# Mamba-2 layer on one core: the first loads of the output projection issued in another order

## The chip, the cores and the metric

The kernel runs on one core of one Trainium2 chip. The metric is the device time of one execution in microseconds (us); lower is better.

## The reference

The layer takes x of 2 sequences x 512 tokens x 512 channels in float32 and returns `x + mamba2(layernorm(x)) + ffn(layernorm(x))`. What matters here is the end of the Mamba-2 branch:

```python
xg = scan_out * silu(gate)                         # [2, 512, 8192]
xr = xg.reshape(b, L, G, INTER // G)               # 8 groups of 1024 channels
xr = xr * rsqrt(mean(xr * xr, axis=-1) + EPS)      # RMS norm within a group
normed = xr.reshape(b, L, INTER) * norm_weight
return normed @ out_proj_w.T                       # [8192] -> [512] per token
```

The sum `x + ffn(...)` has been computed earlier and is added to this projection.

## The kernel before

The program has four stages, each a block with one instruction stream per engine; semaphores order them. Stages one to three do the layernorm, the feed-forward part, the input projection, the convolution and the scan. They leave two arrays in device memory: `gated` (64 tiles of 128 channels x 1024 tokens, the xg above) and `x_plus_ffn` (1024 tokens x 512). Stage four, the output projection, is the one that the change touches; it begins near 1239 us of the profiled span.

**The work of stage four.** The 64 channel tiles form 8 groups (RG) of 8 tiles (KG), and the 1024 tokens form 8 chunks of 128 (TC), the first four of batch 0 and the last four of batch 1 (NC = 4). A step n = 8j + c takes chunk c of group j, so there are 64 steps. Every float32 product is made of three matmuls on values split in a high and a low part (`mm3`, lines 60 to 62), so a step is 8 tiles x 3 = 24 matmuls of 128x512 into one of four PSUM banks (`out_bank`, OB = 4).

**Per step, by engine.**
- ScalarE writes `g_hi` (line 1188) and the squares `g_sq` (line 1190), and in steps n = 3 to 10 one tile `o_hi` of the weights of group 1 (line 1171; later groups follow in the same way, AHEAD = 3 steps after a group begins). In steps with n % 4 == 1, from n = 5 on, it takes a square root for the RMS norm (`root`, line 1176).
- VectorE writes `g_lo` (line 1281), adds the squares up (lines 1212 to 1215), and writes the low part of the weight tile (line 1261). After every fourth step it folds the sums (lines 1221, 1224). In step 5 it also makes the mean of the first four chunks (`mean`, lines 1233 to 1236), the inverse root (`inverse`, lines 1243 to 1246) and the first `finish`: `acc = out_bank * rms + acc` (line 1255). From there on it finishes step n - 5 in step n (BEHIND = 5).
- TensorE, ahead of step n, waits for `g_lo` of n and for `finish` of n - 4, because the four banks are reused. In the middle of some steps it multiplies the folded sums (`total`, line 1310).

**What is loaded, and by which line.** All loads go out from SyncE's queue in program order; a wait in that stream holds back everything behind it. Steps 0 and 1 read chunks that were loaded in stage three. Steps 2 and 3 read `g_raw[:, 0]`, chunks 2 and 3 of batch 0 (line 1129, 1 MB, semaphore `g_loaded[0]`). Steps 4 to 7 read `g_raw[:, 1]`, all of batch 1 (2 MB, semaphore `g_loaded[1]`). `weights(1, 0)` and `weights(1, 1)` load the two halves of group 1's weights, 1 MB each (line 1111), and first wait on SyncE until the half that they overwrite has been read:

```python
sp.wait_ge(s4["o_lo"], at4(j * KG + (HALF * half - HALF - 1)))
```

For `weights(1, 0)` that is the fourth low part of group 0's weights, for `weights(1, 1)` the eighth. `acc` (2 MB) is loaded with `x_plus_ffn`, and its first reader is `finish(0)`, which alone waits for it:

```python
if n == 0:
    dve.wait_ge(acc_loaded, 16)
```

ScalarE in step 3 waits for `weights(1, 0)` ahead of its first `o_hi`, and in step 4, behind that, for `g_loaded[1]`. Behind the first group of loads stands `group(1, 1)` (line 1122), which loads batch 0 of group 1 for step 8.

Of the kernel before, what the change touches and what calls it, by code (L numbers as in the profile page):

```python
# [28 lines left out]
SEQ = 512  # L29
# [35 lines left out]
def layer_kernel(nc, x, w_pairs, w_dt, params, dt_bias, a_log, norm_w, w_out,  # L65
# [6 lines left out]
    with ExitStack() as top:  # L72
# [3 lines left out]
        def sem(name):  # L76
            return sems.enter_context(nc.semaphore(name))
# [35 lines left out]
        def at4(n):  # L113

            return n + (1 + LEND)
# [949 lines left out]
        with ExitStack() as four:  # L1065
# [3 lines left out]
            g_raw = sb("g_raw", [P, BATCH, KG, SEQ])  # L1069
# [15 lines left out]
            g_loaded = [sem(f"g_loaded{b}") for b in range(BATCH)]  # L1085
# [20 lines left out]
            @block.sync  # L1106
            def _(sp):
                def weights(j, half):

                    sp.wait_ge(s4["o_lo"], at4(j * KG + (HALF * half - HALF - 1)))  # L1110
                    sp.dma_start(o_half[half], w_out[bass.ds(j, 1), :, half * HALF:(half + 1) * HALF].rearrange("a p k n -> (a p) k n")).then_inc(o_loaded[half], 16)  # L1111

                def group(j, k):
                    more = not isinstance(j, int) or j + 1 < RG
                    if not more:
                        for b in range(BATCH):
                            sp.wait_ge(gated_stored[b], 16 * TILES)
                    for b in range(BATCH):

                        sp.wait_ge(s4["lo"], at4(j * TC + (NC * b - NC - 1)))  # L1120
                        sp.wait_ge(s4["sq"], at4(j * TC + (NC * b - NC - 1)))
                        sp.dma_start(g_raw[:, b], gated_dram[bass.ds(j * KG, KG), :, bass.ts(b, SEQ)].rearrange("k p n -> p k n")).then_inc(g_loaded[b], 16)
                        if more:
                            weights(j + 1, b)

                def first_group():

                    src = gated_dram[0:KG].rearrange("k p n -> p k n")
                    sp.dma_start(g_raw[:, 0, :, 2 * CH:], src[:, :, 2 * CH:SEQ]).then_inc(g_loaded[0], 16)
                    sp.dma_start(acc[:], ffn_dram.rearrange("(c p) d -> p c d", p=P)).then_inc(acc_loaded, 16)  # L1130
                    weights(1, 0)
                    sp.dma_start(g_raw[:, 1], src[:, :, SEQ:]).then_inc(g_loaded[1], 16)
                    weights(1, 1)

                first_group()
                for j in range(1, RG):
                    group(j, j % 2)
                for c in range(TC):
                    sp.wait_ge(s4["added"], at4((RG - 1) * TC + c))
                    sp.dma_start(out.rearrange("(c p) d -> p c d", p=P)[:, c], acc[:, c]).then_inc(out_stored, 16)  # L1140
                sp.wait_ge(out_stored, 16 * TC)
# [242 lines left out]
```

## Time and profile before

| what | value |
|---|---|
| three runs | 1604.47, 1606.0, 1605.83 us (median 1605.83) |
| profiled execution, its own time | 1604.24 us |
| its span | 1602.5 us |
| TensorE busy | 1581.2 us, 99% of the span |
| VectorE, ScalarE, GpSimd busy | 1164.3, 1195.3, 823.7 us |
| granted TensorE clock, mean | 0.997 of full |
| loads of `g_raw`, `acc` and `w_out` at the start of stage four | six issues of 1 or 2 MB between 1239.3 and 1253.1 us |

The span is that of the engines' work in one profiled execution; the execution's own time is 1.74 us more. All times in the rows below are from the start of that span. TensorE is PE in the rows, its weight loads PEld, VectorE DVE, ScalarE ACT, GpSimd POOL, and SyncE's DMA queue SPq.

### The profile page before, as it was taken

What the parts mean: (1) busy time and instruction counts of PE and PEld (TensorE: products, weight loads), DVE (VectorE), ACT (ScalarE), POOL (GpSimd) and SP (SyncE); (2) the same over time, 40 slices, a digit from 0 to 9 for tenths busy, and PEclk for the clock granted to TensorE, in tenths of its full rate; (3) what the DMA queues carried; (4) which work ended last, traced back from release to release, by engine and by line L of the source; (5) the groups of instructions that cost most, each with busy time, mean ns of one, the idle gap of its engine ahead of it and who ended that gap; (6) DMA issues with size and microseconds to landing.
All of it is one profiled execution on the core that took longest, in us unless ns stands there. A gap on an engine that the chain in (4) does not pass through costs nothing. (4 is left out here: it accounts for less than half of the span.)

```text
span 1602.5 us, 28361 instructions
## 1 busy us (share of the span) xinstructions
PE 1581.2 (99%) x10364; PEld 1339.7 (84%) x10364; DVE 1164.3 (73%) x1991; ACT 1195.3 (75%) x2300; POOL 823.7 (51%) x506
## 2 busy tenths in 40 slices
PE   8999999999999999999999999999998999999999
PEld 7788888888888888888888888888886788888887
DVE  6877667676776767667676766767677888888874
ACT  4575688888888888888888888888888544454441
POOL 2253377676767767676776767677677000000000
PEclk9999999999999999999999999999999999999999
DMA  3022345455464554546455454545546843344411
GB/s 128 27 92 67 120 158 188 175 162 201 150 205 153 186 176 166 197 153 200 155 184 179 161 202 152 204 152 183 180 158 232 303 157 118 128 153 158 158 53 53
DMA packets 125913, 253.40 MB, mean 158 GB/s; under 512 B 8784, under 2 KB 44752, under 8 KB 123600
## 3 DMA queue, kind: packets, MB, share of 16 engines
q1 hardware_dynamic: 125776, 251.59, 46.6%
q8 instruction: 84, 1.38, 0.3%
q14 instruction: 53, 0.43, 0.1%
HBM read 212.76 MB, written 38.80 MB: 157 GB/s over the span
## 5 line engine op out<-in xcount | busy, mean ns | idle before, releaser
L60 PE MATMUL bank<-x_hi,w_hi 128*128 128x512 f32 x1152 | 462.4, 401 | 0.0
L62 PE MATMUL bank<-x_hi,w_lo 128*128 128x512 f32 x1152 | 449.8, 390 | 0.0
L61 PE MATMUL bank<-x_lo,w_hi 128*128 128x512 f32 x1152 | 448.8, 390 | 0.0
L263 DVE SCALAR_TENSOR_TENSOR hs<-bank,par,hs 128x511 f32<-128x511 f32 (+2 forms) x384 | 287.1, 748 | 176.3 <-ACT hs L255 167.2
L889 ACT ACTIVATE em<-rows,cs_tok 128x128 f32<-128x128 f32 x1024 | 311.9, 388 | 3.3 <-DMA rows<-cs_rows 3.3
L1039 POOL TENSOR_TENSOR cg<-grow,c_ch 128x768 f32<-128x768 f32 x128 | 295.2, 2325 | 3.6 <-DMA grow<-cs_grow 3.6
L158 POOL TENSOR_TENSOR w_lo<-w_raw,w_hi 128x1024 fp32r<-128x1024 f32 x73 | 224.2, 3072 | 105.3 <-ACT w_hi L154 105.2
L62 PEld LDWEIGHTS bank<-x_hi,w_lo 128*128 128x128 f32 x1152 | 216.5, 188 | 46.4
L61 PEld LDWEIGHTS bank<-x_lo,w_hi 128*128 128x128 f32 x1152 | 217.2, 189 | 40.8 <-issue 0.5
L60 PEld LDWEIGHTS bank<-x_hi,w_hi 128*128 128x128 f32 x1152 | 217.1, 188 | 40.4 <-issue 0.5
L1030 POOL TENSOR_TENSOR xw<-xd,to_end 128x384 f32<-128x384 f32 x128 | 103.9, 832 | 258.3 <-DVE xd L957 258.3
L966 DVE TENSOR_TENSOR em<-em,cb 128x1024 f32<-128x1024 f32 x128 | 187.4, 1464 | 1.1 <-ACT em L895 1.1
L255 ACT ACTIVATE hs<-bank,par 128x512 f32<-128x512 f32 x128 | 98.7, 771 | 113.1 <-PE bank L62 113.1
L1188 ACT ACTIVATE g_hi<-g_raw 128x1024 fp32r<-128x1024 f32 x62 | 65.7, 1060 | 156.5 <-PE out_bank L62 149.6
L855 PE MATMUL bank<-em,xd 128*64 128x128 f32 x2048 | 180.5, 276 | 1.8 <-POOL cg L1039 1.8
L989 DVE SCALAR_TENSOR_TENSOR yg<-hs,par,bank 128x512 f32<-128x512 f32 x128 | 95.4, 747 | 117.4 <-PE bank L859 70.8
L1047 POOL TENSOR_TENSOR yg<-yg,gate 128x512 f32<-128x512 f32 x128 | 165.0, 1310 | 1.6 <-DVE yg L989 1.6
L859 PE MATMUL bank<-cg,prev 128*64 128x128 f32 x1536 | 149.3, 273 | 0.0
L855 PEld LDWEIGHTS bank<-em,xd 128*64 128x64 f32 x2048 | 121.6, 137 | 24.6 <-issue 24.6
L895 ACT ACTIVATE em<-em 128x1024 f32<-128x1024 f32 x128 | 134.9, 1054 | 0.0
L980 DVE SCALAR_TENSOR_TENSOR prev<-prev,whole,bank 128x64 f32<-128x64 f32 x512 | 115.3, 277 | 17.7 <-ACT prev L901 12.9
L1281 DVE TENSOR_TENSOR g_lo<-g_raw,g_hi 128x1024 fp32r<-128x1024 f32 x62 | 75.9, 1224 | 52.9 <-ACT g_hi L1188 51.8
(177 smaller groups left out, 2637.7 us busy)
## 6 DMA issues: line engine op xcount, KB each, us to landing
rows<-cs_rows SPq DMA_DIRECT2D x128, 512.0 KB, 5.3
grow<-cs_grow SPq DMA_DIRECT2D x128, 384.0 KB, 7.1
w_raw<-w_pairs SPq DMA_DIRECT2D x73, 512.0 KB, 4.9
gated<-yg SPq DMA_DIRECT2D x128, 256.0 KB, 6.2
g_raw<-gated SPq DMA_DIRECT2D x15, 2048.0 KB, 8.1
cb<-w_out SPq DMA_DIRECT2D x16, 1024.0 KB, 5.0
x_plus_ffn<-m_sb SPq DMA_DIRECT2D x8, 256.0 KB, 2.0
acc<-x_plus_ffn SPq DMA_DIRECT2D x1, 2048.0 KB, 10.5
```

The costliest lines, as they stand in the source:

```text
L60: pe.matmul(out, a_hi, b_hi, start=first, stop=False)
L61: pe.matmul(out, a_hi, b_lo, start=False, stop=False)
L62: return pe.matmul(out, a_lo, b_hi, start=False, stop=last)
L158: pool.tensor_tensor(w_lo[:, slot], w_raw[:], w_hi[:, slot].bitcast(F32), ALU.subtract).then_inc(ring["lo"], 1)
L263: dve.scalar_tensor_tensor(dst[:, back:], bank[:, 0:SEQ - back], now[:, TAPS - 1 - back:TAPS - back], dst[:, back:], ALU.mult, ALU.add).th ...
L855: last = pe.matmul(y_bank[b][bass.ts(h, HD), c], xd[:, b, c, bass.ts(h, HD)], em[:, b, h, c], start=True, stop=c == 0)
L859: last = pe.matmul(y_bank[b][bass.ts(h, HD), c], prev[:, b, c - 1, bass.ts(h, HD)], cg[:, b, h, c - 1], start=False, stop=True)
L889: act.activation(em[:, b, h, c], rows[:, b, h, bass.ts(c, CH)], ACT.Relu, scale=-1.0, bias=cs_at(t, b, c, h)).then_inc(s[DROPS[b]], 1)
L895: act.activation(em[:, b], em[:, b], ACT.Exp, scale=-1.0).then_inc(s["exp_done"], 1)
L966: dve.tensor_tensor(em[:, b].rearrange("p h c l -> p h (c l)"), em[:, b].rearrange("p h c l -> p h (c l)"), cb[:, b, q:q + 1].rearrange("p ...
L1039: pool.tensor_tensor(cg[:, b].rearrange("p h c l -> p h (c l)"), grow[:, b], c_ch[:, t % G, b:b + 1].rearrange("p b c l -> p b (c l)").to_ ...
L1047: pool.tensor_tensor(yg[:, b], yg[:, b], gate[:, t % 2, b], ALU.mult).then_inc(s["gated"], 1)
```

## The change

Only the order of five DMA issues of SyncE changes. The load of batch 1's gated rows comes directly behind that of batch 0's, then the first half of the weights, and only then `acc`. Sizes, sources, destinations, semaphores and waits stay.

```diff
 src = gated_dram[0:KG].rearrange("k p n -> p k n")
 sp.dma_start(g_raw[:, 0, :, 2 * CH:], src[:, :, 2 * CH:SEQ]).then_inc(g_loaded[0], 16)
+sp.dma_start(g_raw[:, 1], src[:, :, SEQ:]).then_inc(g_loaded[1], 16)
+weights(1, 0)
 sp.dma_start(acc[:], ffn_dram.rearrange("(c p) d -> p c d", p=P)).then_inc(acc_loaded, 16)
-weights(1, 0)
-sp.dma_start(g_raw[:, 1], src[:, :, SEQ:]).then_inc(g_loaded[1], 16)
 weights(1, 1)
```

On SyncE's queue, at the start of stage four, the difference reads as follows (`cb` is the memory that the weights are loaded into, `b4_o_lo` the semaphore that counts low parts of weights; a row marked + or - is in the changed kernel or the one before alone).

```order
 L1106 UNCONDITIONAL_BRANCH [waits barrier_Pool_Activation_PE_DVE_SP_release]
 L1129 DMA g_raw<-gated 128x8x256
-L1130 DMA acc<-x_plus_ffn 128x8x512
-L1111 DMA cb<-w_out 128x2048 [waits b4_o_lo]
-L1132 DMA g_raw<-gated 128x8x512
+L1130 DMA g_raw<-gated 128x8x512
+L1111 DMA cb<-w_out 128x2048 [waits b4_o_lo]
+L1132 DMA acc<-x_plus_ffn 128x8x512
 L1111 DMA cb<-w_out 128x2048 [waits b4_o_lo]
 L1122 DMA g_raw<-gated 128x8x512 [waits b4_sq,b4_lo]
```

The 2 MB of gated rows have moved ahead of the first wait on `b4_o_lo`, and the 2 MB of `acc` behind it.

No other engine's stream changes. This is VectorE's in both kernels from `g_lo` of step 5 to the first `finish`, with what each instruction waits for.

```order
 L1281 TENSOR_TENSOR g_lo<-g_raw,g_hi 128x1024 [waits b4_hi]
 L1233 SCALAR_TENSOR_TENSOR picked<-sum_bank,own 128x16 [waits b4_added,b4_sum_full,ready4]
 L1235 TENSOR_REDUCE rms<-picked 128x4 [waits chain4]
 L1236 TENSOR_SCALAR rms<-rms 128x4 [waits chain4]
 L1212 TENSOR_TENSOR g_sq<-g_sq 128x512 [waits b4_sq]
 L1213 TENSOR_TENSOR g_sq<-g_sq 128x256 [waits chain4]
 L1215 TENSOR_TENSOR g_red<-g_sq 128x128 [waits b4_turned,chain4]
 L1261 SCALAR_TENSOR_TENSOR o_lo<-cb,nw_now,o_hi 128x512 [waits b4_o_hi]
 L1243 RECIPROCAL rms<-rms 128x4 [waits b4_root,b4_ms]
```

Three more small operations (lines 1244 to 1246) and then `finish(0)` follow, which waits for `acc_loaded`. Nothing in this stream has moved; what moves is when the two loads that it depends on land.

## Rows read from the trace of the kernel before

**Rows 1.** The page: busy us (share of the span) x instructions.
```profile
PE 1581.2 (99%) x10364; PEld 1339.7 (84%) x10364; DVE 1164.3 (73%) x1991; ACT 1195.3 (75%) x2300; POOL 823.7 (51%) x506
```

**Rows 2.** Windows of stage four: length, busy of each engine, PEclk, DMA share, GB/s.
```profile
1242.00:1247.00 5.00, 4.89 (x12) 3.86 (x13) 4.93 (x10) 2.78 (x4) 2.93 (x6) 0.50 1.03 367
1247.00:1266.60 19.60, 19.60 (x88) 16.00 (x86) 15.43 (x29) 10.83 (x13) 0.00 (x0) 1.00 0.97 371
1266.60:1268.80 2.20, 0.11 (x1) 0.00 (x0) 2.06 (x7) 2.20 (x4) 0.00 (x0) 1.00 0.00 0
1268.80:1599.30 330.50, 330.38 (x1470) 273.60 (x1470) 261.11 (x488) 149.17 (x181) 0.00 (x0) 1.00 0.37 127
```

**Rows 3.** Chain that ended last, in order of time: start, us, what.
```profile
1243.11 16.06 DMA g_raw<-gated
...
1267.95 0.76 DVE acc L1255
```

**Rows 4.** TensorE in order of time: start, us, what [idle before <-releaser].
```profile
1242.11 0.77 PE L60 MATMUL out_bank<-x_hi,g_hi 128*128 128x512 f32 x1 [6.20 <-DVE g_lo L1281]
...
1246.94 0.46 PE L62 MATMUL out_bank<-x_hi,g_lo 128*128 128x512 f32 x1
...
1255.19 0.39 PE L62 MATMUL out_bank<-x_hi,g_lo 128*128 128x512 f32 x1
...
1258.14 0.29 PE L1310 MATMUL sum_bank<-g_fold,same 128*128 128x16 f32 x2
...
1266.32 0.39 PE L62 MATMUL out_bank<-x_hi,g_lo 128*128 128x512 f32 x1
1268.85 0.47 PE L60 MATMUL out_bank<-x_hi,g_hi 128*128 128x512 f32 x1 [2.15 <-DVE acc L1255]
1269.16 0.39 PE L61 MATMUL out_bank<-x_lo,g_hi 128*128 128x512 f32 x1
```

**Rows 5.** DMA issues near 1239.7, 1242.7, 1243.1, 1245.5, 1253.1: last number us to landing.
```profile
g_raw<-gated SPq DMA_DIRECT2D x1, 1024.0 KB, 5.4
acc<-x_plus_ffn SPq DMA_DIRECT2D x1, 2048.0 KB, 10.5
cb<-w_out SPq DMA_DIRECT2D x1, 1024.0 KB, 10.0
g_raw<-gated SPq DMA_DIRECT2D x1, 2048.0 KB, 16.1
cb<-w_out SPq DMA_DIRECT2D x1, 1024.0 KB, 16.2
g_raw<-gated SPq DMA_DIRECT2D x1, 2048.0 KB, 13.9
```

**Rows 6.** SyncE's queue in order of time: start, us, what.
```profile
1239.31 0.37 SPq L1129 DMA_DIRECT2D g_raw<-gated  x1
1239.73 0.61 SPq L1130 DMA_DIRECT2D acc<-x_plus_ffn  x1
1242.73 0.34 SPq L1111 DMA_DIRECT2D cb<-w_out  x1
1245.47 3.77 SPq L1111 DMA_DIRECT2D cb<-w_out  x1
1253.11 0.36 SPq L1122 DMA_DIRECT2D g_raw<-gated  x1
```

**Rows 7.** ScalarE in order of time, steps 3 and 4.
```profile
1252.78 0.72 ACT L1171 ACTIVATE o_hi<-cb,nw_now 128x512 fp32r<-128x512 f32 x1 [2.33 <-DMA cb<-w_out]
1259.20 1.06 ACT L1188 ACTIVATE g_hi<-g_raw 128x1024 fp32r<-128x1024 f32 x1 [5.69 <-DMA g_raw<-gated]
```

**Rows 8.** VectorE in order of time, steps 3 to 6.
```profile
1255.86 0.75 DVE L1261 SCALAR_TENSOR_TENSOR o_lo<-cb,nw_now,o_hi 128x512 fp32r<-128x512 f32 x1
1260.29 1.23 DVE L1281 TENSOR_TENSOR g_lo<-g_raw,g_hi 128x1024 fp32r<-128x1024 f32 x1 [3.68 <-ACT g_hi L1188]
...
1271.80 0.74 DVE L1255 SCALAR_TENSOR_TENSOR acc<-out_bank,rms,acc 128x512 f32<-128x512 f32 x1
```

## Prediction

> **What bounds the kernel now.** I read the page first: TensorE is busy 99% of the span [rows 1]. So a change in loads can only give what TensorE spends idle, or at a low clock, in the stage that it touches. The windows of stage four show where that is [rows 2]. In 1242 to 1247 the engine works at a granted clock of 0.50, its 1.2 GHz level, after 6.20 us of idling [rows 4]; from 1247 on it has 1.00, 2.4 GHz. It then has no pause to 1266.6, is busy 0.11 of 2.20 us, and after that 330.38 of 330.50 us up to its last matmul. So stage four has one hole behind its start, and everything behind the hole is TensorE back to back: what the hole shrinks by, the end comes earlier by.
>
> What stands in the hole? Step 4's first matmul starts at 1268.85 and was released by VectorE's `acc`, that is by `finish(0)`, which must empty the PSUM bank that step 4 reuses [rows 4]. The chain of work says why `finish(0)` is that late [rows 3, 7, 8]: the 2 MB of batch 1's gated rows take 16.06 us, then come `g_hi` of step 4 at 1259.20, `g_lo` of step 4 at 1260.29, and VectorE's whole program up to `finish(0)` at 1267.95. ScalarE had stood 5.69 us for these rows [rows 7] and VectorE 3.68 us behind it [rows 8]. The late load doesn't hold step 4's own data back from TensorE (`g_lo` was there at 1261.5, five microseconds early); it delays the emptying of a bank, which VectorE's program puts behind the work of steps 4 and 5.
>
> **When the loads land.** Issue time plus time to landing [rows 5, 6]: batch 0's rows 1239.31 + 5.4 = 1244.7; `acc` 1239.73 + 10.5 = 1250.2; first weights 1242.73 + 10.0 = 1252.7; batch 1's rows 1243.11 + 16.1 = 1259.2; second weights 1245.47 + 16.2 = 1261.7; the next group's rows 1253.11 + 13.9 = 1267.0. They land in the order of issue, and the DMA engines are full (0.97 to 1.03 [rows 2]). So the queue is the resource: each load lands when those ahead of it are through. Per landing, the 2 MB take 5.5 us (`acc`), 6.5 us (batch 1's rows) and 5.3 us (the next group's), the 1 MB of weights 2.5 us.
>
> **The change, part by part.**
>
> Batch 1's rows, second instead of fourth. They are issued at about 1239.73, where `acc` was, and land at 1244.7 + 5.5 to 6.5 = 1250.2 to 1251.2, at least 8 us earlier.
>
> The first weights stay third, their wait is the same, and 4 MB in all have then gone through as before: 1252.7, or 1253.7 if the gated rows keep their 6.5 us. ScalarE waits for them ahead of `g_hi` of step 4, so they are what is late next. `o_hi` takes 0.72 us and `g_hi` 1.06 [rows 7], so `g_hi` of step 4 is ready at 1254.6 to 1255.6.
>
> VectorE's next gap. Its `o_lo` of step 3 started at 1255.86 [rows 8] behind steps 0 to 3, none of which change. It takes 0.75 us, and the idle time behind it goes, so `g_lo` of step 4 starts at 1256.61 instead of 1260.29: 3.68 us earlier. `g_hi` has been ready for 1.0 to 2.0 us by then, so VectorE, not a load, sets this time.
>
> To `finish(0)`. From `g_lo` of step 4 to the start of `finish(0)` it was 1267.95 - 1260.29 = 7.66 us with no idle time on VectorE. I keep it. Its inputs hold: the sum on TensorE runs at 1258.14 [rows 4] and is read behind `g_lo` of steps 4 and 5, 1.23 us each, so after 1259.0; step 1's last matmul, which `g_hi` of step 5 needs, is through at 1255.19 + 0.39 = 1255.6 [rows 4]; the root follows the mean as before. So `finish(0)` may start at 1264.3.
>
> `acc`, fourth instead of second. It is issued at 1243.11 behind the wait of the weights, and lands where batch 1's rows did, at 1259.2, or at 1258.2 with its own 5.5 us. Only `finish(0)` waits for it, at 1264.3: 5 us of cover. If the cover were gone, all of VectorE's program behind it would stand, and TensorE with it.
>
> The second weights stay fifth at 1261.7, for step 7, which is TensorE's at about 1266.6 + 3 x 5.5 = 1283. The next group's rows are issued behind waits on steps 2 and 3, which do not move. Issues on SyncE: the same five, so 0.
>
> TensorE. `finish(0)` ends 0.75 us after its start and step 4 followed 0.15 us later (1268.85). So VectorE lets step 4 go at 1264.27 + 0.90 = 1265.2. But TensorE is through with step 3 only one matmul slot after 1266.32: 1266.55. (A slot is 0.23 us: 48 of them lie between 1255.19 and 1266.32 [rows 4].) The later of the two counts. Step 4 starts at 1266.55, and the hole closes with 1.4 us to spare. Next could be step 5's bank: `finish(1)` started 3.85 us after `finish(0)` (1271.80 [rows 8]), so at 1268.1, and step 5 begins 24 slots behind step 4, at 1272.1. There is no new hole.
>
> **The sum.** 1268.85 - 1266.55 = 2.30 us, and the first matmul after a rest takes a slot of 0.31 us rather than 0.23 [rows 4], which gives 0.08: 2.4 us. The profiled execution took 1604.24, so 1601.8. Its time lies 1.6 us under the median of the three runs, 1605.83; against this median it is 1603.4 us, 0.15% less. A measurement of this kernel can tell about 0.2% (3.2 us) from no change, so the likeliest is a real gain that hardly counts as one.
>
> **What the sum depends on: the clock at the start.** In the kernel before, the hole swallows whatever TensorE loses in its slow first stretch, since VectorE sets the start of step 4. After it, TensorE does. It does twelve matmuls from 1242.11 to 1246.94, 4.83 us, against 12 x 0.23 = 2.7 at full clock, so 2.1 us hang on it. Each microsecond more at the low level takes about 0.47 us off the gain, and each less gives as much. The Trainium skill (TensorE: Matmul & The Clock Gate, Part 1) says that activity releases the low clock and that the moment of it differs between runs of one kernel by half a microsecond or so either way. By that page the gain would be 2.2 to 2.6 us; the one trace here can't show a spread.
>
> **The rivals.**
>
> 1. *The clock returns at once or much earlier.* Then TensorE would be ready at 1264.5, VectorE's 1265.2 decides, and the gain is the 3.7 us that VectorE stood: 1602.1. For it: nothing in the change; the same idle stretch of 6.20 us stands ahead of step 0. Chance 0.06.
>
> 2. *The gain is partly given back, by a late load.* Either the first weights land later, because gated rows are slower to fetch than `acc` (6.5 against 5.5 us is a sign of it), or `acc` does. Weights may land up to 1256.2 for nothing (1254.8 keeps VectorE, 1.4 more is spare), and the gain is gone at 1258.5. `acc` may land up to 1265.65; then step 4 starts 0.9 us after it lands. If it were last of all six loads, 1267.0, step 4 would start at 1267.9 and the gain be 0.95 us: 1604.9. Against it: in the rows every load landed in order of issue. The Trainium skill (DMA: Bandwidth & Descriptors, Queues, rings and completion order) says that completion isn't first in, first out per issuing engine, since a DMA is spread over engines that finish apart; the six landings here do not show it. By that rule alone the result would be this 1604.9. Chance 0.13, with times from 1603.6 to 1605.8.
>
> 3. *The change does nothing,* because something else holds VectorE until 1268: the root's table load on ScalarE, or the mean's sum. The rows of before have no such wait within the 7.66 us. 1605.8, chance 0.06.
>
> 4. *Slower: `acc` becomes what `finish(0)` waits for, longer than the old hole.* Its place is the head of VectorE's queue at 1264.3. It decides when `acc` lands after 1267.95, where step 4 would start at the old 1268.85; 0.2% slower needs 1271.2, 28 us after its issue. The longest landing seen is 16.2 us [rows 5]. At twice that, 1275.5, step 4 would start at 1276.4: 7.5 us lost, 1613.4. For it speaks only that `acc` now goes out behind a semaphore wait with 1 MB and 2 MB beside it; against it, that all loads of this stretch were through at 1267.0 and their bytes stay. Chance 0.04.
>
> The forecast itself gets 0.71.
>
> **How the numbers follow.** Faster by over 0.2%: rival 1, and of the forecast's 0.71 the part in which the scatter of the median (the three runs span 1.53 us) adds the missing 0.8 us, about 0.16: 0.22. Slower by over 0.2%: rival 4 and a bit of scatter, 0.05. The rest, 0.73, is within 0.2%. The range goes from rival 1's 1602.1, less 0.4 for scatter, to the 1605.8 of no change: 1601.7 to 1605.8. That leaves out rival 4 and the outer scatter.
>
> **What the changed profile would show.** Batch 1's rows land 10.5 to 11.5 us after issue and ScalarE no longer waits for them; the wait for the first weights (2.33 us) stays or grows to 3.3. `g_lo` of step 4 follows `o_lo` with no idle time, near 1256.6. `acc` lands 15 to 16 us after its issue, before `finish(0)` at 1264.3. TensorE's idle 2.15 us ahead of step 4 is gone, the window 1266.6 to 1268.8 is full, and the last matmul ends 2.4 us earlier. I am wrong if `finish(0)` waits for a DMA, if `g_hi` of step 4 waits beyond 1256.6 for a load, if TensorE has a new idle time in steps 4 to 8, or if the low clock lasts longer than 4.8 us.

## The result, and the profile after

The changed kernel takes 1601.93 us (median of 10 runs, 1601.23 to 1604.14), the kernel before 1605.36 us (10 runs, 1604.47 to 1609.13): ratio 0.9977, 95% interval 0.9967 to 0.9986. That is 0.23% faster, 3.4 us between the medians, where 0.15% was forecast. The absolute time lies in the range, but the likeliest outcome named, a gain under 0.2%, did not happen.

The profiled execution of the changed kernel took 1604.14 us, its span 1602.4: next to nothing less than before. Most of the gain is hidden there by a late start. Here are ScalarE's first `g_hi`, two that follow, and VectorE's last `acc`.

```profile
1242.34 1.06 ACT L1188 ACTIVATE g_hi<-cb 128x1024 fp32r<-128x1024 f32 x1 [2.94 <-PEq L119]
...
1255.85 0.73 ACT L1171 ACTIVATE o_hi<-cb,nw_now 128x512 fp32r<-128x512 f32 x1 [2.75 <-DMA cb<-w_out]
1256.48 1.04 ACT L1188 ACTIVATE g_hi<-g_raw 128x1024 fp32r<-128x1024 f32 x1
```
```profile
1599.24 0.75 DVE L1255 SCALAR_TENSOR_TENSOR acc<-out_bank,rms,acc 128x512 f32<-128x512 f32 x1 [4.69 <-PE out_bank L62]
```

Stage four began at 1242.34, where before it began at 1239.69: 2.65 us late. Nothing that the change touches lies ahead of it. The windows of the first 25 us show TensorE at a granted clock of 0.68 in one of them, where the trace before had 1.00 in all; the three traces of the case with such a stretch (this one, e8 and e4 below) begin stage four at 1241.8 to 1242.3, the eleven others at 1239.3 to 1240.6.

```profile
10.00:15.00 5.00, 2.97 (x25) 2.43 (x23) 4.72 (x13) 3.17 (x6) 2.17 (x2) 1.00 0.96 372
15.00:20.00 5.00, 4.69 (x14) 3.80 (x15) 4.45 (x13) 0.72 (x3) 0.32 (x1) 0.68 0.38 147
```

So whole spans mislead here, and the measure below is the length of stage four, from the start of the first `g_hi` to the start of the last `acc`. In this trace it is 1599.24 - 1242.34 = 356.90 us. Before it was 359.65 (1239.69 to 1599.34, the starts of these two instructions in that trace): 2.75 us more.

The loads landed as follows (issued at 1241.96, 1242.38, 1245.38 and 1245.76; the last number is us to landing).

```profile
g_raw<-gated SPq DMA_DIRECT2D x1, 1024.0 KB, 5.9
g_raw<-gated SPq DMA_DIRECT2D x1, 2048.0 KB, 10.9
cb<-w_out SPq DMA_DIRECT2D x1, 1024.0 KB, 10.4
acc<-x_plus_ffn SPq DMA_DIRECT2D x1, 2048.0 KB, 16.2
```

They answer to [rows 5]: batch 1's rows now need 10.9 us instead of 16.1, `acc` 16.2 instead of 10.5. ScalarE no longer stands for the gated rows ahead of step 4 (5.69 us in [rows 7]); it stands 2.75 us for the weights, as it had 2.33. On VectorE, which stood 3.68 us [rows 8], nothing is idle any more:

```profile
1258.51 0.74 DVE L1261 SCALAR_TENSOR_TENSOR o_lo<-cb,nw_now,o_hi 128x512 fp32r<-128x512 f32 x1
1259.17 1.22 DVE L1281 TENSOR_TENSOR g_lo<-g_raw,g_hi 128x1024 fp32r<-128x1024 f32 x1
...
1266.82 0.75 DVE L1255 SCALAR_TENSOR_TENSOR acc<-out_bank,rms,acc 128x512 f32<-128x512 f32 x1
```

And the windows of TensorE, which answer to [rows 2], have no hole: busy 2.20 of 2.20 us where it was 0.11.

```profile
1245.00:1249.00 4.00, 4.00 (x10) 3.13 (x11) 3.97 (x7) 2.30 (x3) 2.73 (x5) 0.50 1.07 385
1249.00:1266.60 17.60, 17.60 (x79) 14.54 (x79) 17.00 (x34) 11.98 (x14) 0.00 (x0) 1.00 1.04 396
1266.60:1268.80 2.20, 2.20 (x11) 1.84 (x10) 2.14 (x4) 0.83 (x2) 0.00 (x0) 1.00 0.54 199
```

### The profile page after: what moved, and what is told of

Its sections match the earlier page's. It is cut to its first block and busy times, and to the rows that moved or that the text cites. A ratio compares the mean times of both kernels' runs of the same rounds, so it can differ in the third digit from the quotient of the medians.

```text
span 1602.4 us, 28361 instructions
## 1 busy us (share of the span) xinstructions
PE 1582.0 (99%) x10364; PEld 1340.1 (84%) x10364; DVE 1168.2 (73%) x1991; ACT 1195.6 (75%) x2300; POOL 823.0 (51%) x506
## 5 line engine op out<-in xcount | busy, mean ns | idle before, releaser
L966 DVE TENSOR_TENSOR em<-em,cb 128x1024 f32<-128x1024 f32 x128 | 191.8, 1498 | 1.1 <-ACT em L895 1.1
L980 DVE SCALAR_TENSOR_TENSOR prev<-prev,whole,bank 128x64 f32<-128x64 f32 x512 | 115.3, 277 | 16.3 <-ACT prev L901 10.9
## 6 DMA issues: line engine op xcount, KB each, us to landing
acc<-x_plus_ffn SPq DMA_DIRECT2D x1, 2048.0 KB, 16.2
```

Of the source, the lines that this page charges most:

```text
L966: dve.tensor_tensor(em[:, b].rearrange("p h c l -> p h (c l)"), em[:, b].rearrange("p h c l -> p h (c l)"), cb[:, b, q:q + 1].rearrange("p ...
```

## The experiments

Each ratio is of runs made beside runs of the kernel before, on one chip; e8 and e9 are one profiled execution each and have none. The three other columns come from the kernel's one profile. The sum of step 5 (line 1310) is a mark in the middle of step 5 that every trace has; its time is from the first `g_hi`. From step 4's start to this mark it is 8.3 us where the clock stays up; the text gives it where it is more.

| kernel | ratio, 95% interval | hole ahead of step 4 | sum of step 5 | stage four |
|---|---|---|---|---|
| before, the trace above | | 2.15 us | 37.44 us | 359.65 us |
| before, again (e8) | | 3.14 | 39.47 | 361.68 |
| before, again (e9) | | 2.50 | 39.18 | 361.39 |
| change | 0.9977 [0.9967, 0.9986] | none | 34.70 | 356.90 |
| change (e1) | 0.9982 [0.9973, 0.9991] | none | 34.67 | 356.88 |
| change (e7) | 0.9974 [0.9963, 0.9985] | none | 34.93 | 357.14 |
| weights behind acc (e2) | 1.0007 [0.9999, 1.0016] | 2.83 | 39.50 | 361.71 |
| acc last of five (e3) | 0.9976 [0.9967, 0.9985] | none | 35.03 | 357.23 |
| acc behind group 1 (e4) | 0.9988 [0.9979, 0.9997] | 1.52 | 36.41 | 358.61 |
| before, kept awake (e5) | 1.0007 [0.9998, 1.0016] | 4.24 | 39.33 | 361.53 |
| change, kept awake (e6) | 0.9977 [0.9968, 0.9986] | 0.17 | 33.67 | 355.88 |
| change, kept awake (e12) | 0.9970 [0.9960, 0.9980] | 0.18 | 33.64 | 355.85 |
| before, hole filled (e10) | 0.9999 [0.9990, 1.0008] | 0.38 left | 37.38 | 359.59 |
| before, awake and filled (e11) | 0.9995 [0.9986, 1.0004] | 0.32 left | 37.48 | 359.68 |

### The change again

> The changed kernel as it is, timed again beside the kernel before. Theory A (the hole ahead of step 4 closes; behind it TensorE is back to back): the gain is the hole, 2.3 us, plus what TensorE loses less at its low clock, so 2.4 to 3.1 us, ratio 0.9981 to 0.9985; from the first matmul of step 0 to that of step 4 it takes 24 us instead of 26.7. Theory B (part of the measured gain of 3.4 us came from which runs happened to start well in the first 50 us of the program): the same interval within stage four, but a ratio that moves by 0.05% from the first measurement. Theory C (something else in the kernel became faster, too): the ratio stays at 0.9977 or less and the stage-four interval doesn't account for it.

> The changed kernel once more, beside the two with extra matmuls, so that they are compared on one chip. Theory A: 2.4 to 3.1 us faster than the kernel before.

Ratio 0.9982 and 0.9974. All 28 runs of the changed kernel against 100 of the one before, over the chips used, give means of 1602.6 and 1606.1 us: 3.5 us less, interval 2.9 to 4.0. Stage four in these traces is as in the first. The ratio of e1 alone fits theory A, and B as well; all runs together tell more. The extra over 2.4 us is no luck of the runs, and of theory A's 2.4 to 3.1 us only the upper end lies in the interval. Theory C was right in part: something more is saved. But it lies within stage four, as is shown below, where theory C put it outside.

### Half of the change: the weights stay behind acc

```diff
 sp.dma_start(g_raw[:, 1], src[:, :, SEQ:]).then_inc(g_loaded[1], 16)
-weights(1, 0)
 sp.dma_start(acc[:], ffn_dram.rearrange("(c p) d -> p c d", p=P)).then_inc(acc_loaded, 16)
+weights(1, 0)
 weights(1, 1)
```

> Half of the change: batch 1's gated rows second as in the change, but acc third and the first weights fourth (order: rows of batch 0, rows of batch 1, acc, weights, weights). Theory A: ScalarE stands in step 3 for the weights ahead of g_hi of step 4; they now land when 6 MB are through, some 16.5 to 17 us after step 0's first matmul where the changed kernel had 10.6 to 11, so g_lo of step 4 starts within 1 us of where it was before and the gain is gone: within 1 us of the kernel before. Rival: only the early gated rows matter, and the gain stays at 2.4 to 3.1 us.

The gain is gone (1.0007), as expected. The waits in its trace show why. ScalarE stands for the weights, VectorE behind it, and the hole is back.

```profile
ACT o_hi L1171 <- DMA cb<-w_out: 8.6, 1, 8.6
...
DVE o_lo L1261 <- ACT o_hi L1171: 3.9, 1, 3.9
...
PE out_bank L60 <- DVE acc L1255: 2.8, 1, 2.8
```

The early gated rows alone are worth nothing while the weights stand behind `acc`. The other half, early weights with the gated rows behind `acc`, was not run; that it would gain nothing either is argued from ScalarE's wait for those rows in [rows 7]. This trace showed more. TensorE in order of time from the end of the hole:

```profile
1269.38 0.47 PE L60 MATMUL out_bank<-x_hi,g_hi 128*128 128x512 f32 x1 [2.83 <-DVE acc L1255]
...
1270.39 0.51 PE L61 MATMUL out_bank<-x_lo,g_hi 128*128 128x512 f32 x1
1270.70 0.63 PE L62 MATMUL out_bank<-x_hi,g_lo 128*128 128x512 f32 x1
1271.13 0.63 PE L60 MATMUL out_bank<-x_hi,g_hi 128*128 128x512 f32 x1
...
1273.26 0.63 PE L62 MATMUL out_bank<-x_hi,g_lo 128*128 128x512 f32 x1
1273.69 0.51 PE L60 MATMUL out_bank<-x_hi,g_hi 128*128 128x512 f32 x1
```

Matmuls 0.43 us apart, where 0.23 is usual, are TensorE at 1.2 GHz: 1.1 us after the hole its clock fell, and it came back near 1273.9. From step 4's start to the sum of step 5 it takes 9.88 us (1269.38 to 1279.26), against 8.28 in the trace of before (1268.85 to 1277.13): another 1.6 us, which no length of the hole shows.

### How much cover acc has

In e3 `acc` follows the second weights, as the diff shows; in e4 the same line stands in `group(1, 1)` instead, behind batch 0's rows of group 1.

```diff
 weights(1, 0)
-sp.dma_start(acc[:], ffn_dram.rearrange("(c p) d -> p c d", p=P)).then_inc(acc_loaded, 16)
 weights(1, 1)
+sp.dma_start(acc[:], ffn_dram.rearrange("(c p) d -> p c d", p=P)).then_inc(acc_loaded, 16)
```

> acc behind the second weights, as the last of the five loads. Theory A: it lands about 2.5 us later than in the changed kernel, some 19.6 us after step 0's first matmul, still 2.5 us before finish(0) could start, so nothing changes: the same gain as the changed kernel, no DMA wait on VectorE. Rival: acc is already what finish(0) waits for; then the kernel is about 2.5 us slower than the changed one.

> acc behind the first gated rows of group 1, so the last of six loads, when 9 MB are through. Theory A: it lands about 25 us after step 0's first matmul, finish(0) waits for it by some 2.7 us, and step 4 starts 0.9 us after the landing, at about 25.8 us: 1.3 to 1.7 us slower than the changed kernel, still 1 us faster than the one before. The profile shows VectorE waiting for a DMA ahead of acc, line 1255. Rival (acc's landing never matters): the time of the changed kernel.

Both came as expected. With `acc` fifth nothing changes (0.9976). With it sixth VectorE stands for it and part of the gain is given back (0.9988; 1.8 us slower than e1 between means, interval 0.7 to 2.9). VectorE's instruction, and what TensorE then waits for:

```profile
1269.00 0.75 DVE L1256 SCALAR_TENSOR_TENSOR acc<-out_bank,rms,acc 128x512 f32<-128x512 f32 x1 [2.79 <-DMA acc<-x_plus_ffn]
```
```profile
1269.90 0.47 PE L60 MATMUL out_bank<-x_hi,g_hi 128*128 128x512 f32 x1 [1.52 <-DVE acc L1256]
```

Line 1256 is line 1255 of the other kernels. Step 4 starts 0.90 us after the load is there, and 28.12 us after the first `g_hi`, 25.7 us after step 0's first matmul. After this hole of 1.52 us the clock stayed at 1.00.

### TensorE kept awake ahead of step 0

The first piece stands at the end of TensorE's stage three, the second in stage four ahead of the wait for `g_lo` of step 0.

```diff
+after(pe, "taps", 2 * TILES - 1)
+for _ in range(10):
+    pe.matmul(bank[:, 0, 0:P], ident[:], tri[:], start=True, stop=True)
```
```diff
+if n == 0:
+    for _ in range(10):
+        pe.matmul(sum_bank[:, 1], o_hi0[:, 0, 0:P], o_hi0[:, 1], start=True, stop=True)
```

> The kernel before, with 20 extra matmuls whose results nobody reads, put where TensorE stands idle ahead of step 0 (10 small ones at the end of stage three, 10 at the start of stage four), so that it comes to step 0 at the 2.4 GHz level. Theory A: step 0 to 3 end about 2 us earlier, but step 4 still starts when finish(0) is done, so the hole grows by 2 us and the time stays within 0.5 us of the kernel before. Rival (TensorE sets the time everywhere): 2 us faster.

> The changed kernel with the same 20 extra matmuls. Theory A: the low-clock stretch of 4 to 5 us, which costs TensorE 1.8 to 2.1 us, is gone; step 4 is then let go by VectorE, 1.4 us earlier than TensorE came to it, so 1.0 to 1.4 us faster than the changed kernel and 3.7 us faster than the one before (ratio 0.9977). A TensorE idle time of 0.3 to 0.7 us ahead of step 4 shows with VectorE's acc as its releaser. Rival (the clock at the start does not matter here either): the time of the changed kernel.

Put in the kernel before, these make nothing faster. The hole becomes 4.24 us long, as theory A says, and the clock falls behind it. The time is 0.07% more (1.3 us between means, interval 0.4 to 2.1), where it was expected within 0.5 us. Step 4's first matmul, and the window behind the hole:

```profile
1269.53 0.47 PE L60 MATMUL out_bank<-x_hi,g_hi 128*128 128x512 f32 x1 [4.24 <-DVE acc L1258]
```
```profile
1270.00:1273.00 3.00, 3.00 (x9) 2.29 (x9) 2.93 (x6) 1.75 (x3) 0.00 (x0) 0.61 0.00 0
```

In the changed kernel the extra matmuls shorten stage four by 1.26 us against e7 (357.14 to 355.88) and by 1.0 us against the two other traces. Step 4 now waits 0.17 us for VectorE, less than the 0.3 to 0.7 expected, and starts 25.38 us after the first `g_hi` (1239.36): the limit that the prediction worked out from VectorE's program, 1265.2 less 1239.69.

```profile
1264.74 0.47 PE L60 MATMUL out_bank<-x_hi,g_hi 128*128 128x512 f32 x1 [0.17 <-DVE acc L1258]
```

But 1.0 to 1.4 us were expected in the runs, and their ratio was the changed kernel's (0.9977 against e7's 0.9974), so it was run again.

> The changed kernel with the 20 extra matmuls once more, since its stage four was 1.3 us shorter in the first profile but its runs were not. If the stage sets the time, the ratio to the kernel before is 0.9970 or less (4.8 us, that is 3.6 of the change and 1.2 of the clock). If the extra matmuls cost as much elsewhere, it is again that of the changed kernel, 0.9974 to 0.9982; the profile shows the first g_hi to the last acc in 355.9 us in either case.

0.9970, stage four 355.85 us. Over both sets, 20 runs, the mean is 1601.8 us, 0.8 us under the changed kernel's 28 (interval 1.6 less to equal). It is the fastest of the kernels here, 0.27% under the one before, but its lead over the plain change is not beyond doubt.

### Does the kernel before lose its clock, too?

> The kernel before, one more profile. Theory D (new: the hole ahead of step 4 costs its 2.3 us and, in some executions, a fall of TensorE's clock to 1.2 GHz just behind it, as the runs with holes of 2.8 and 4.2 us showed): in this or the next profile the windows behind step 4's start have a granted clock well under 1.00 and the fold's sum in step 5 is 38.5 to 39.5 us after the first g_hi instead of 37.4; where the clock stays, 37.4. Theory A alone (the hole costs only its own length): 37.4 in both.

> As the profile before it: under theory D some of the profiles of the kernel before show the clock fall behind the hole, under theory A alone none does.

Both new traces of the kernel before show it. The windows of the second, from the hole on, are these.

```profile
1266.00:1268.50 2.50, 0.08 (x1) 0.00 (x0) 2.34 (x8) 2.50 (x4) 0.00 (x0) 1.00 0.01 2
1268.50:1270.00 1.50, 1.42 (x6) 1.23 (x7) 1.50 (x2) 1.50 (x2) 0.00 (x0) 1.00 0.00 0
1270.00:1273.40 3.40, 3.40 (x9) 2.61 (x9) 3.33 (x7) 0.80 (x2) 0.00 (x0) 0.52 0.21 39
```

Nine matmuls in 3.40 us, at 0.52 of the clock. Step 4's start and the sum of step 5 are

```profile
1268.59 0.47 PE L60 MATMUL out_bank<-x_hi,g_hi 128*128 128x512 f32 x1 [2.50 <-DVE acc L1255]
...
1278.46 0.29 PE L1310 MATMUL sum_bank<-g_fold,same 128*128 128x16 f32 x2
```

so 9.87 us lie between them, against 8.28 in the first trace, from 1268.85 [rows 4] to this row:

```profile
1277.13 0.29 PE L1310 MATMUL sum_bank<-g_fold,same 128*128 128x16 f32 x2
```

That is 1.59 us for the clock. In e8 it is 9.88, with a hole of 3.14 us:

```profile
1271.38 0.47 PE L60 MATMUL out_bank<-x_hi,g_hi 128*128 128x512 f32 x1 [3.14 <-DVE acc L1255]
...
1281.26 0.29 PE L1310 MATMUL sum_bank<-g_fold,same 128*128 128x16 f32 x2
```

The trace that the prediction had was the one in three in which the clock stayed.

The record also lists the mean granted clock of most runs, though not where in the program it was lost. It is 0.9966 on average over 90 runs of the kernel before and 0.9973 over the 28 runs of the changed one. The difference, 0.00064 (interval 0.0003 to 0.0010) of 1604 us, is 1.0 us of clock (0.5 to 1.5). At 1.6 us for one fall, that is an estimate of two falls in three executions, and 2.4 and 1.0 us together make 3.4 of the 3.5 us measured.

### The hole kept, but filled

The extra matmuls stand behind step 3 and ahead of the wait for step 4's bank: 8 in e10, and 16 in e11, which also has the 20 of e5.

```diff
+if n == OB:
+    for _ in range(8):
+        pe.matmul(sum_bank[:, 1], o_hi0[:, 0, 0:P], o_hi0[:, 1], start=True, stop=True)
```

> The kernel before with 8 extra matmuls (1.8 us at full clock, results read by nobody) between step 3 and the wait for step 4's bank, so the hole stays as long but TensorE works in most of it. Theory D: the clock no longer falls behind it in any execution, step 4 starts as before, and the mean is 0.4 to 1.2 us lower than that of the kernel before; this is the part of the change's gain beyond 2.4 to 2.8 us. Theory A alone: no difference.

> The kernel before with the 20 extra matmuls ahead of step 0 and 16 more (3.7 us) in the hole, which is 4.2 us long there. Theory D: the fall of the clock behind the hole that the run with the 20 alone had (1.6 us) is gone, sum of step 5 at 37.4 to 37.8 us after the first g_hi instead of 39.3, and the time is that of the kernel before within 0.6 us. Rival (the 20 matmuls cost the 1.3 us elsewhere, by their instructions or their place): still 1.3 us slower than the kernel before.

In both profiles the clock stays at 1.00 behind the hole, and step 4 still starts when VectorE lets it. The filled kernel before, and then e11:

```profile
1266.97 1.97 PE L1319 MATMUL sum_bank<-x_hi 128*128 128x512 f32 x8
1269.32 0.50 PE L60 MATMUL out_bank<-x_hi,g_hi 128*128 128x512 f32 x1 [0.38 <-DVE acc L1255]
```
```profile
1264.36 3.79 PE L1325 MATMUL sum_bank<-x_hi 128*128 128x512 f32 x16
1268.46 0.50 PE L60 MATMUL out_bank<-x_hi,g_hi 128*128 128x512 f32 x1 [0.32 <-DVE acc L1258]
```

Stage four is 359.59 and 359.68 us, that of the one trace without a fall, and e11's is 1.85 us less than the 361.53 of e5, which has no matmuls in the hole. The times of these two bear it out. Against the kernel before on its own chip, e5 is 1.27 us slower and e11 0.75 us faster between means (a little more than the 0.6 expected): 2.0 us apart, interval 0.9 to 3.2. The mean granted clock listed for their runs, 11 each, rises from 0.9975 to 0.9994. That is 3 us of clock, more than one fall; where the rest was lost in e5 the list does not show. e10 is less clear. Its ratio is 0.9999: between the means it is 0.1 us faster, and 0.4 to 1.2 were expected. Its interval reaches to 0.9990, so this neither shows nor excludes them.

## Why the prediction was right and wrong

**The bound and the place.** The place is right. The hole ahead of step 4 closed, and behind it TensorE stayed back to back. But "what the hole shrinks by, the end comes earlier by" leaves out what the hole does to the clock of the work behind it; see the sum.

**The landings.** Right. Counted from the first `g_hi` (1239.69 before), the first weights let `o_hi` start at 13.5 us in the changed trace and at 13.0 in e1, where 13.0 to 14.0 was forecast. `acc` took 16.2 and 15.8 us, against 15 to 16.

**VectorE's program.** Right to 0.1 us. `g_lo` of step 4 started 16.83 us after the first `g_hi` (forecast 1256.61, so 16.92), `finish(0)` 24.48 us (forecast 24.58): 7.65 us apart, as kept. Of the spare time of 1.4 us, 1.0 to 1.3 were there: in e6, where TensorE came first and waited 0.17 us for VectorE, step 4 started that much earlier than in the three traces of the change.

**The cover of acc.** Right: 5 us were forecast, and a landing one place later cost nothing, two places later a wait. That the weights must pass `acc`, too, since ScalarE waits for them first, e2 bears out.

**The sum.** Wrong in its size, and with it the forecast. "1268.85 - 1266.55 = 2.30 us ... 2.4 us" priced the hole by its length in one execution. Stage four gained 2.75 us against that execution, of which some 0.35 is the shorter slow stretch in steps 0 and 1 that was named under "the clock at the start". But against the other two traces of the kernel before the changed kernel gains 4.8 and 4.5 us. Two things are missing in the term. First, the hole was 3.14 and 2.50 us long there. Step 4 started 29.59 and 29.31 us after the first `g_hi` instead of 29.16, and for the rest TensorE was through with step 3 earlier; the hole takes up both. Second, the clock fell behind it, which cost 1.6 us: the prediction put this at nothing. The mean of the three traces of before is 360.9 us, of the three of the changed kernel 357.0: 3.9 us, against 3.5 (2.9 to 4.0) between the means of runs. That the pause without work causes the fall, and that this costs time, is shown by e5 against e11: only work in the pause was added, the fall went, and the runs became 2.0 us faster. That it makes up the rest of the change's gain fits in size (two traces of three, and 1.0 us by the listed clocks), but the direct test of that by time, e10, is inconclusive.

**The clock term.** The prediction applied the low clock to the start of the stage and not to the pause that it was about to price. The Trainium skill (TensorE: Matmul & The Clock Gate, Part 1) says that the throttled state is the default and that activity releases it. From that one would ask whether a pause costs the clock, the one that the change removes as well. In the traces it often did: pauses of 2.50, 2.83, 3.14 and 4.24 us were each followed by a stretch at 1.2 GHz, those of 1.52 and 2.15 us were not. The window behind the hole in [rows 2] has 1.00, and a single trace was taken for the rule. The price of the slow stretch at the start was a little high: 2.1 us, where the first sum (line 1310) comes 16.03 us after step 0's first matmul in the trace of before and 14.26 in e5, 1.8 us less.

**The rivals.** A gain of 3.7 us was on the list as rival 1, at 0.06 and for another reason (the clock at the start). Late loads, no effect and a slower kernel did not happen. The chance of faster by over 0.2%, 0.22, was too low: the hole of the one trace was the shortest of the three, and the fall of the clock could only add to its price. That the median stayed inside the stated range is owed in part to the width of the range, which rival 1 had set.

## What to carry to other kernels

Price a pause of TensorE by its length and by the clock that may be lost behind it, and look at more than one trace for either. A wait of TensorE for another engine hides changes of its clock ahead of the wait; once the wait is gone, they show. When a load is moved up, move all that its consumer waits for first: here the gated rows were worth nothing while the weights, which ScalarE takes ahead of them, stayed behind `acc`.

## What the runs showed of the hardware

The clock did not fall in the pause but after it: 0.4 us after work had begun again in e8, 1.1 us in e2 and e5 and 1.5 us in e9, in the middle of back-to-back matmuls, and each time some eight of them ran at 1.2 GHz. Extra matmuls of 1.97 us in a pause of 2.35 us, whose results nobody reads, went with a clock of 1.00 throughout. Loads of 1 and 2 MB on one queue landed in the order of issue in all fourteen traces, a load of 2 MB 5.2 to 6.8 us after the one before it.
